# Attention turns scheduled two steps later, and GpSimd's side work parted over more steps

**Profiler page.** The page is one execution under the profiler, slowest core; times in us unless marked ns, Lnnn a source line. Parts: engine busy times, 40 slices in busy tenths (PEclk is TensorE's granted clock), DMA queues, the critical chain, the costliest instruction groups (busy, mean ns, idle before and its releaser), DMA issues.

```text
span 966.8 us, 18515 instructions
## 1 busy us (share of the span) xinstructions
PE 717.7 (74%) x5753; PEld 565.6 (59%) x5753; DVE 687.4 (71%) x1936; ACT 614.2 (64%) x1584; POOL 600.0 (62%) x814
## 2 busy tenths in 40 slices
PE   3577866778777777666887799878887695986852
PEld 1345554556566656444666576757766674885852
DVE  2676887878788878775988788877787884462532
ACT  3697976987888678765887588768675484110000
POOL 4565655965566368886654388668675397244464
PEclk9999887999899879796999799879898798998985
DMA  2373534332233034211453345424553255688831
GB/s 73 82 198 88 143 91 145 111 91 77 61 128 87 17 116 142 67 51 34 132 155 102 83 150 160 123 64 122 168 169 104 69 149 157 202 249 260 262 117 34
DMA packets 86177, 116.83 MB, mean 121 GB/s; under 512 B 10516, under 2 KB 66239, under 8 KB 86079
## 3 DMA queue, kind: packets, MB, share of 16 engines
q1 hardware_dynamic: 81982, 107.26, 37.6%
q0 software_dynamic: 4096, 8.40, 2.8%
HBM read 92.99 MB, written 26.82 MB: 124 GB/s over the span
## 4 chain that ended last, share of the span: by engine, by line
PE 28%; DVE 25%; issue 15%; POOL 14%; ACT 13%; DMA 4%; SPq 1%; POOLq 0%; ACTq 0%; DVEq 0%; PEldq 0%
DVE modt L829 7%; POOL ering L574 7%; DVE nmax L1002 6%; ACT ering L776 5%; PE misc L1076 5%; PE tbank L1063 4%; ACT tring L724 4%; PE upbank L1117 3%; PE misc L1024 3%; PE upbank L1109 3%; POOL og L650 3%; PE sbank L1132 2%; POOL x_scratch L634 2%; DVE mid L979 2%; PE misc L1031 2%
## 5 line engine op out<-in xcount | busy, mean ns | idle before, releaser
L574 POOL TENSOR_TENSOR ering<-ering,rden 128x512 f32<-128x512 f32 (+3 forms) x512 | 356.3, 720 | 248.7 <-DVE rden L817 247.2
L776 ACT ACTIVATE ering<-sbank,nmax 128x512 f32<-128x512 f32 (+3 forms) x512 | 269.7, 531 | 99.7 <-DVE nmax L1002 95.1
L829 DVE SCALAR_TENSOR_TENSOR modt<-tring,ha,tbank 128x512 f32<-128x512 f32 (+1 forms) x384 | 250.1, 651 | 72.7 <-ACT tring L724 71.9
L724 ACT ACTIVATE tring<-tbank,hb,hs 128x512 f32<-128x512 f32 (+1 forms) x384 | 264.1, 714 | 49.1 <-PE tbank L1063 46.4
L1002 DVE TENSOR_REDUCE nmax<-sbank 128x1 f32<-128x512 f32 (+3 forms) x512 | 236.9, 484 | 54.6 <-PE sbank L1134 53.3
L1063 PE MATMUL tbank<-ident,ering 128*128 128x128 f32 x1280 | 223.1, 296 | 58.3 <-POOL ering L574 43.6
L1063 PEld LDWEIGHTS tbank<-ident,ering 128*128 128x128 f32 x1280 | 153.8, 152 | 92.7 <-POOL ering L574 55.2
L1132 PE MATMUL sbank<-kstack,qstack 128*128 128x512 bf16 (+3 forms) x512 | 147.5, 327 | 25.4 <-DMA kstack<-k_scratch 11.4
L776 ACT ACTIVATION_READ_ACCUMULATOR ering<-sbank,nmax 128x1 f32 x512 | 106.7, 208 | 0.0
L1134 PE MATMUL sbank<-causal,identb 128*128 128x128 bf16 x512 | 103.9, 234 | 0.0
L1117 PE MATMUL upbank<-wr,mid 128*128 128x128 f32 x488 | 73.9, 299 | 27.4 <-DVE mid L979 26.9
(11 more groups left out here) (158 smaller groups left out, 851.5 us busy)
## 6 DMA issues: line engine op xcount, KB each, us to landing
wr<-w_scratch SPq DMA_DIRECT2D x99, 578.0 KB, 4.3
qstack<-q_scratch SPq DMA_DIRECT2D x192, 32.0 KB
xg<-x_scratch SPq DMA_DIRECT2D x21, 256.0 KB, 3.1
o_scratch<-osl SPq DMA_DIRECT2D x21, 256.0 KB, 4.7
w_scratch<-L_ffn_W SPq DMA_DIRECT2D x16, 256.0 KB
q_scratch<-qpart SPq DMA_DIRECT2D x24, 128.0 KB, 2.8
k_scratch<-kpart SPq DMA_DIRECT2D x24, 128.0 KB, 2.6
kstack<-k_scratch SPq DMA_DIRECT2D x32, 96.0 KB
```

Source lines behind the costliest of these rows:

```text
L574: g.tensor_tensor(e, e, rden[:, h % ERING, i:i + 1].to_broadcast([P, w]), ALU.mult).then_inc(s_prob, 1)
L724: a.activation(tring[:, n % TRING, 0:w], tbank[:, c, 0:w], ACT.Tanh, bias=hb[:, h % H:h % H + 1], scale=hs[:, h % H:h % H + 1]).then_inc(s ...
L776: a.activation(ering[:, h % ERING, P_OFF[q]:P_OFF[q] + w], sbank[:, Q_BANK[i], Q_COL[i]:Q_COL[i] + w], ACT.Exp, bias=nmax[:, h % ERING, i: ...
L829: v.scalar_tensor_tensor(modt[:, mod_place(h), CHUNK_OFF[c]:CHUNK_OFF[c] + w], tring[:, n % TRING, 0:w], ha[:, h % H:h % H + 1], tbank[:, ...
```

**Timings so far.**

| | before |
|---|---|
| median of 3 runs | 968.55 us (968.19 to 970.38) |
| profiled execution, its own time | 968.59 us |
| its span | 966.8 us |
| mean granted clock of PE | 0.896 |
| PE busy | 717.7 us (74%) |
| DVE busy | 687.4 us (71%) |
| ACT busy | 614.2 us (64%) |
| POOL busy | 600.0 us (62%) |

**Task.**

```python
probs = softmax(where(causal, q @ k.T / sqrt(hd), -inf))          # B=8, H=16, T=512
fire = sigmoid(softplus(steepness) * (probs - 0.1 * abs(threshold)))
mod = probs * (fire + sigmoid(leak) * (1 - fire))
y = (mod / (sum(mod) + 1e-8)) @ v
x = layernorm(x + y @ W_proj + b_proj)
h = x @ W_in + b_in
route = top2(softmax(h @ W_gate + b_gate))                        # made to sum to 1
moe = sum_e route_e * (relu(h @ W1[e] + b1[e]) @ W2[e] + b2[e])   # E=8, width 512
out = layernorm(x + moe @ W_out + b_out)
```

**Modification.** Turns, product, weighing of values and all that follows in a batch move two steps later (some by three, the scatter by one). The expert sets start two to five steps later. The bias of the values is added in four steps (14 to 17) rather than in one (8), and the residual's bias at step 48 rather than 30. Where an output is summed within the 512 steps of attention, its three instructions are two steps apart, and what follows them moves by four or five steps more. The instructions themselves are the same.

```diff
--- before.py
+++ after.py
@@ -64,17 +64,17 @@
 SETRING = 3
 
 
-T_LAG, STT_LAG = 7, 9
+T_LAG, STT_LAG = 9, 11
 T_AT = [0, 1, 3]
-PV_LAG, YT_LAG = 25, 27
-YT_TURN, PROJ, LN1_AT, POW1_AT, LN1B_AT, T1T, HROW, HT, GATE, POS = 77, 79, 80, 81, 83, 84, 86, 88, 92, 96
-SLOTS_AT, SCATTER_AT, T1B_AT = 97, 101, 116
+PV_LAG, YT_LAG = 27, 29
+YT_TURN, PROJ, LN1_AT, POW1_AT, LN1B_AT, T1T, HROW, HT, GATE, POS = 79, 81, 82, 83, 85, 87, 89, 91, 94, 98
+SLOTS_AT, SCATTER_AT, T1B_AT = 99, 102, 118
 XT, QPROJ, KPROJ, VPROJ, C2_AT = 33, 35, 37, 44, 46
 
 W2S_AT, W_ROWS_AT, W_ROWS_EVERY, CLEAR_AT = 20, 34, 6, (26, 84)
 
 
-MOE_FIRST = [136, 296, 424, 520, 555]
+MOE_FIRST = [140, 300, 428, 522, 560]
 MOE_EVERY = [8, 5, 4, 1.5, 1]
 SCATTER_EVERY = [4, 4, 4, 2, 0.25]
 GATHER_EVERY = [4, 4, 4, 2, 2, 1, 1, 0.5]
@@ -92,9 +92,11 @@
         GATHER[b] = max(U[TILE0[g + 1] - 1] + 5, free)
         free = GATHER[b] + int(2 * NT * GATHER_EVERY[b])
 Z_AT = {b: GATHER[b] + int(2 * NT * GATHER_EVERY[b]) + 2 for b in range(B)}
-ZT_LAG, OUT_LAG, LN2_LAG, POW2_LAG, LN2B_LAG = 2, 4, 5, 6, 8
+
+SUM_LAG, ZT_LAG, OUT_LAG, POW2_LAG, LN2B_LAG = [[wide if Z_AT[b] < B * STEPS else close for b in range(B)]
+                                                for wide, close in ((4, 0), (7, 2), (9, 4), (11, 6), (13, 8))]
 SCATTERED_AT = [STEPS * bs[-1] + SCATTER_AT + int(2 * NT * len(bs) * SCATTER_EVERY[g]) for g, bs in enumerate(SETS)]
-END = Z_AT[B - 1] + LN2B_LAG + 2
+END = Z_AT[B - 1] + LN2B_LAG[B - 1] + 2
 
 
 def misc_table():
@@ -109,7 +111,7 @@
         if b + 1 < B:
             uses += [(at + XT, 2, "xT", b + 1), (at + QPROJ, 2, "q", b + 1), (at + KPROJ, 2, "k", b + 1),
                      (at + VPROJ, 2, "v", b + 1)]
-        uses += [(Z_AT[b] + ZT_LAG, 6, "zT", b), (Z_AT[b] + OUT_LAG, 6, "out", b)]
+        uses += [(Z_AT[b] + ZT_LAG[b], 6, "zT", b), (Z_AT[b] + OUT_LAG[b], 6, "out", b)]
     for g, bs in enumerate(SETS):
         uses.append((STEPS * bs[-1] + POS, 4, "pos", g))
     for q, at in enumerate(XG_AT):
@@ -514,7 +516,7 @@
                     if s == U[QUAD_TILES[q][-1]] + 4:
                         store_outputs(q)
                 for b in range(B):
-                    if s == Z_AT[b] + LN2B_LAG + 1:
+                    if s == Z_AT[b] + LN2B_LAG[b] + 1:
                         sp.wait_ge(s_ln2, b + 1)
                         sp.dma_start(out_t[b], osb[:, :, :]).then_inc(s_out, 16)
             sp.wait_ge(s_out, 16 * B + 1)
@@ -586,21 +588,20 @@
                 if sub == 2 and h < B * H:
                     normalise(h, 0)
                     normalise(h, 1)
-                b = batch_at(s, 8)
-                if b is not None:
-                    pool.wait_ge(s_vst, b + 1)
-                    pool.wait_ge(s_pv, NG * b)
-                    if b == 0:
-                        pool.wait_ge(s_small, SMALL)
-                    for n in range(NT):
-                        ins = g.tensor_tensor(vaug[:, n, :, 0:HD], vst[:, n, :].rearrange("p (h d) -> p h d", d=HD),
-                                              bv[:, :].rearrange("p (h d) -> p h d", d=HD), ALU.add)
-                    ins.then_inc(s_vaug, 1)
+                for n in range(NT):
+                    b = batch_at(s, 14 + n)
+                    if b is not None:
+                        pool.wait_ge(s_vst, b + 1)
+                        pool.wait_ge(s_pv, NG * b)
+                        if b == 0:
+                            pool.wait_ge(s_small, SMALL)
+                        g.tensor_tensor(vaug[:, n, :, 0:HD], vst[:, n, :].rearrange("p (h d) -> p h d", d=HD),
+                                        bv[:, :].rearrange("p (h d) -> p h d", d=HD), ALU.add).then_inc(s_vaug, 1)
                 b = batch_at(s, POW1_AT)
                 if b is not None:
                     pool.wait_ge(s_var[0], b + 1)
                     g.tensor_tensor(rstd[0][:, :], ve[0][:, :], mhalf[:, :], ALU.pow).then_inc(s_rstd[0], 1)
-                b = batch_at(s, 30)
+                b = batch_at(s, 48)
                 if b is not None:
                     pool.wait_ge(s_xres, 16 * (b + 1))
                     g.tensor_tensor(xres[:, :, :], xres[:, :, :], bp[:, :].unsqueeze(1).to_broadcast([P, NT, C]),
@@ -651,19 +652,20 @@
                                 out=og[:, b % 2, j, t, :], out_offset=None, in_=o_dram[m][:, :],
                                 in_offset=bass.IndirectOffsetOnAxis(ap=slots[:, m % SETRING, j, tt:tt + 1], axis=0))\
                                 .then_inc(s_gat[b % 2], 16)
-                    if s == Z_AT[b]:
-                        t0 = NT * SETS[m].index(b)
-                        pool.wait_ge(s_gat[b % 2], gathered(b))
-                        for j in range(2):
+                    for j in range(2):
+                        if s == Z_AT[b] + j * SUM_LAG[b] // 2:
+                            t0 = NT * SETS[m].index(b)
+                            pool.wait_ge(s_gat[b % 2], gathered(b))
                             g.tensor_tensor(og[:, b % 2, j, :, :], og[:, b % 2, j, :, :],
                                             wts[:, m % SETRING, j, t0:t0 + NT].unsqueeze(2).to_broadcast([P, NT, C]),
                                             ALU.mult).then_inc(s_zw, 1)
+                    if s == Z_AT[b] + SUM_LAG[b]:
                         pool.wait_ge(s_zw, 2 * b + 2)
                         if b:
                             pool.wait_ge(misc_filled, USE["zT", b - 1])
                         g.tensor_tensor(z[:, :, :], og[:, b % 2, 0, :, :], og[:, b % 2, 1, :, :], ALU.add)\
                             .then_inc(s_z, 1)
-                    if s == Z_AT[b] + POW2_LAG:
+                    if s == Z_AT[b] + POW2_LAG[b]:
                         pool.wait_ge(s_var[1], b + 1)
                         g.tensor_tensor(rstd[1][:, :], ve[1][:, :], mhalf[:, :], ALU.pow).then_inc(s_rstd[1], 1)
 
@@ -691,7 +693,7 @@
 
             def keep_v(b):
                 if b:
-                    act.wait_ge(s_vaug, b)
+                    act.wait_ge(s_vaug, NT * b)
                 misc_copy("v", b, vst[:, :, :].rearrange("p n c -> p (n c)"))
                 act.wait_ge(misc_emptied, USE["v", b])
                 act.sem_inc(s_vst, 1)
@@ -992,7 +994,7 @@
                         dve.wait_ge(s_t1b, b)
                     layernorm_apply(t1, 0, b, s_ln1)
                 for b in range(B):
-                    if s == Z_AT[b] + LN2B_LAG:
+                    if s == Z_AT[b] + LN2B_LAG[b]:
                         dve.wait_ge(s_out, 16 * b + 1)
                         dve.wait_ge(s_clear, 32)
                         layernorm_apply(osb, 1, b, s_ln2)
@@ -1068,7 +1070,7 @@
 
                 misc_free("pv", gg)
                 pe.wait_ge(s_mod, CHUNKS * GROUP * (gg + 1))
-                pe.wait_ge(s_vaug, gg // NG + 1)
+                pe.wait_ge(s_vaug, NT * (gg // NG + 1))
                 for k in range(NT):
                     w = P * (NT - k)
                     for j in range(GROUP):
```

**Outcome.** Change in run time: +2.9%.

| | before | after |
|---|---|---|
| median | 968.37 us (964.58 to 970.38, 4 runs) | 996.08 us (994.08 to 998.77, 4 runs) |
| ratio to before | | 1.0293, 95% interval 1.0248 to 1.0337 |
| span of the profiled execution | 966.8 us | 997.0 us |
| PE busy | 717.7 us | 727.1 us |
| DVE busy | 687.4 us | 688.1 us |

The kernel became slower by 2.9%, where a gain of about 1% had been forecast. The busy times of DVE, ACT and POOL moved by 2 us or less and PE's by 9.4 us, at a mean clock that was no lower, so what was lost was lost mostly in waits.

What follows compares the result with a forecast made beforehand. The prediction held that no single engine bounds the attention and time is lost where one in-order program catches up with another. Its sum was 968.5 - 10 + 4 - 3, about 959.5 us, range 946 to 974 us.

Steps and rivals of the forecast that it cites:

- The slack for GpSimd: Attention: two more steps for POOL before PE needs a head; a quarter of PE's 43.6 us wait gained, about 10 us less.
- The meetings in the bank: The one misc bank: sixteen new meetings, each waiting for ACT's copy, about a quarter of a microsecond net, cost 4 us.
- The tail: End of kernel: the seventh batch's sum comes ahead of the last gathers, into POOL's 5.34 us wait; 3 us less.
- The parted side work: POOL in attention: values' bias moved behind the product it waited 9.6 us for, sums parted; no size of its own.
- the strongest alternative: Misc bank: new meetings stall PE and ACT over 1 us each, DVE's load sets pace; 975 us; slower at 0.21.

**Why the prediction was wrong.**

**The main cause.** The change moved the turns and the products by two of a head's four steps. VectorE then has to multiply a tanh before it takes the next head's row maxima, ScalarE runs its next exponentials and tanh only after those maxima, and this loop lengthens a plain head (one with no expert tile or other side work beside it) from 4.08 to 4.45 us, from its first exponential to that of the next. With the turns and products alone put back to 7 and 9 steps a plain head took 4.08 us again, so it is their place that makes the loop (that kernel as a whole took 1024.24 us; the weighing of values then stood in the same step as a head's turns and ahead of them). With the whole schedule, bank table and all, late by exactly two steps the kernel took 982.35 us; with it late by a whole head, 959.24 us. The two have the same order of uses in the bank, and "late" is against the scores of the same head. These 23.1 us of phase are the larger part of the loss in the kernel's time; the other is the 13.7 us from 982.35 to 996.08, for the new neighbours in the bank together with the later starts of the expert sets. Nearly all of the 23.1 us show in the attention: the last of the 512 score products came at 814 against 792 us. The loop in plain heads explains about half of that: the 30 shortest of the 127 distances between heads add up to 11.0 us more with two steps than with four. How the phase costs the rest, in heads with other work beside them, stays open. The prediction took the two steps for slack only, and its sum held that they would shorten the time by about 10 us. This is the step that failed: it had no term for where the two steps land within a head, which cost 23.1 us, and its 4 us for the bank were too few as well.

**The slack for GpSimd: the wait went, the time did not.** The prediction expected most of TensorE's 43.6 us of waiting for GpSimd to go, and a quarter of it to reach the end. The wait fell to 6.6 us. The most that this can be worth without the phase is seen between the kernel with only the side work parted (963.59 us, 46.7 us of such waits) and the one that is late by a whole head (959.24 us, 3.5 us): 4.4 us, a tenth. Even this may be less, as the granted clock differs: with only the side work parted single executions took from 960.56 us at a clock of 0.909 to 965.88 us at 0.899, and late by a whole head it was 0.911 to 0.914. In part the wait only changed its name: the turns stood idle for 48.6 us in all rather than 63.5, now mostly until VectorE had multiplied. In a plain head the wait was not on the path: one in which the turns waited 1.36 us for GpSimd took 4.09 us, with ScalarE busy throughout.

**The meetings in the bank: right kind, too small.** The one PSUM bank that serves all small products was expected to cost 4 us, for sixteen new meetings of the weighing of values with the next batch's values or a turn of the hidden rows. In the kernel's table there are fourteen, seven of each. Giving the uses their old neighbours back, with the turns left late by two steps, brought the last score from 841 to 814 us, and the time from 996.08 to 982.35. About half of these 27 us came from meetings that the prediction had not counted: the later starts of the expert sets put nine turns of gathered rows one step ahead of a weighing of values (before the change no such turn stood nearer ahead of one than three steps). With the old starts alone, two such turns are left, and the last score came 14 us earlier, though the kernel then took 994.13 us, as the tail was 11 us longer. The other 13 us lie in what it named (the next batch's values and the turn of hidden rows beside the weighing) and in the counting of places, which came between two projections; the runs don't part these.

**The tail: right in kind, larger than said.** The prediction counted 3 us less in the tail, as the seventh batch's sum comes ahead of the last gathers. It did: its weighings and addition ran from 966.40 to 969.77 us, the last eight gathers from 970.42 on, where before the sum had stood between the fourth and the fifth of them. From the last score to the end it was about 7 us less. From the last expert product it went from 34.5 us (932.3 to 966.8) to 30.0 us (967.0 to 997.0), and with the old starts put back it was 34.7 us, so it hangs on those starts: they set the order of sum and gathers. The waits of about 5 us before a power instruction, into which the sum was to go, stayed (4.19 and 6.38 us).

**The parted side work.** It was worth 4.0 us with the old numbers (963.59 against 967.61, ratio 0.9951 with 0.9927 to 0.9974), and GpSimd's wait of 9.6 us before the values' bias went as said. Beside the new numbers it was worth 17.8 us (1013.83 with the side work whole, 996.08 with it parted).

**The account** of the last score, from single profiles and to about 1 us (the profiled execution of the kernel after was the longest of its four, 998.77 us): 804 before, less 7 for the parting (797), less 5 for four steps of slack (792), plus 22 for the phase (814), plus 27 for the neighbours in the bank and the expert starts (841). The terms hold along this path only: the parting alone was worth 4.0 us in one place and 17.8 in another. In the attention the neighbours cost more than the phase; in the kernel's time less, as the later starts gave some of it back in the tail. That the time might rise was named as the strongest alternative, by the bank's meetings, at 975 us. It was 21 us too low, and it lacked the phase and the meetings with the turns of gathered rows.

**A symptom that looked like a cause.** ScalarE's wait for the weighing of values rose from 8.5 to 43.6 us, and at first it looked like a cost of its own. But where no expert tile is mixed in, a head with a weighing took 4.90 us in the kernel after (103.21 to 108.11), and 5.03 us (100.19 to 105.22) in the kernel that is late by a whole head, where that wait is 8.1 us in all. Whether the wait costs time beside expert tiles stays open.

The Trainium skill (Perfetto Trace Analysis, section Optimization Strategy) says that a gap which repeats through a stretch, on the engine that should be saturated, can mean too few buffers for the next tile. Here such a gap, 0.50 us before a plain head's first exponential on ScalarE in the kernel two steps late, was gone with the same buffers in the kernel four steps late, by a shift of the order alone. So in this case the measurement points to the order. The same section's advice, to follow a gap to the semaphore that ends it and that to its instruction, leads here from the exponential to the row maxima and on around the loop.

**What to carry to other kernels.**

A lag between software-pipelined stages has two effects, slack and phase: it says how early the work may be, and behind which other instructions it queues in each in-order engine. Shift by whole periods to get the slack alone, or write the instruction order of one period down for every engine and look for a loop before shifting by a part of one. A wait in the profile is worth removing only as far as the time from one period to the next falls: measure the start-to-start time of the periods, plain ones and those with other work beside them, and compare that rather than the sum of waits.

**What was not expected.**

- The weighing of values was itself slower: its products were busy for 89.8 us (mean 497 ns) in the kernel after, against 75.9 us (437 ns) before and 78.1 us (446 ns) with the old expert starts put back. They followed turns of gathered rows there, but what made them longer was not found out.
- The latest schedule was the fastest: four steps late gave 959.24 us, two steps 982.35 us, and the turns put back to seven steps with all else late 1024.24 us. The time is not monotonous in the lag.
- The two halves of the change are far from additive: the same parting of GpSimd's side work was worth 4.0 us with one set of numbers and 17.8 us with the other.
- What follows the last expert product took 30.0 us in the kernel after and 34.7 us with the old expert starts put back, with the same instructions: the later start of the last set (560 rather than 555) puts an output's sum ahead of the last gathers.
